# Three first loads instead of two, and key products of the first channels per two batches, in a two-layer cross-attention kernel on eight cores

## The chip, the cores and the metric

The kernel runs on the 8 cores of one Trainium2 chip. Each core computes 4 of the 32 batches and there is no exchange between cores. The metric is the device time in microseconds of the slowest core. The engines of a core are named as in the profile: PE (TensorE matmul), PEld (TensorE weight load), DVE (VectorE), ACT (ScalarE), POOL (GpSimd) and SP (SyncE, which only issues transfers here).

## The reference, cut to what matters

Per batch there are 64 tokens `x` (latents of the first layer) and 64 tokens `ctx`, each with 256 channels. The first layer is an attention whose keys and values come from both sets of tokens and whose queries come from `x` alone, then an output product, a normalisation, and a two-layer MLP with gelu. The second layer is an attention of `x` against `ctx` with 8 heads.

```python
h = jnp.concatenate([x, latents], axis=1)          # 128 tokens, 256 channels
q = (latents @ q_w + q_b).reshape(b, k_len, NH, DH)
kv = (h @ kv_w + kv_b).reshape(b, p + k_len, NH, DH, 2)
kmat, v = (kv[..., 0], kv[..., 1])
attn = jnp.einsum('bkhd,bnhd->bhkn', q, kmat) / DH  # masked, softmax, times v
...
out = jax.nn.gelu(out @ mlp_w1 + mlp_b1) @ mlp_w2 + mlp_b2
```

The change touches only the computation of `kmat` (and how `h` and the key half of `kv_w` come on chip). All of this is in f32.

## The kernel before, in words

Every engine works through a list of steps written out by hand (`ORDER`, lines 31 to 67). A step waits on semaphores for what it needs (`plan()`, lines 97 to 202, says what that is), issues its instructions and counts up the semaphore of its engine. Which of the 8 PSUM banks a product uses is a second hand-written list (`BANKS`). Nothing is reordered at run time: an engine whose next step isn't ready stands still.

SP issues all loads in one queue, in the order `h0 h1 sm wq msk wv ctx l1w w2 w1 xq wo2` (line 66), without a wait between them. `h0` and `h1` are the tokens transposed, channels on partitions: `h0` holds channels 0 to 127 of all 512 tokens (4 batches of 128) and, behind them in each row, the 256 output columns of the key weight for these channels. `h1` holds the same for channels 128 to 255. Each is 128 rows of 3 KB, 384 KB, and is written to `hk[0]` or `hk[1]` (lines 241 to 243). `sm` holds biases and small constants, `wq` the query weight, `msk` the mask, `wv` the value weight and an identity.

PE's list begins `K.1.0 K.0.0 K.0.1 Q.0 Q.1 K.1.1 s.0.0 s.0.1 V.0 ...`. Step `K.m.kt` (lines 398 to 404) is the product of output half `m` of the keys with channel half `kt` of all 512 tokens; `kt` 0 opens the sum in the bank of `K.m` and `kt` 1 closes it. `K.1.0` and `K.0.0` need only `h0`, `K.0.1` needs `h1`. `Q.m` (lines 405 to 413) is the query product over the 256 latent tokens, with both channel halves and `wq`. The f32 product of one step is run by PE as two records: each `K` step shows as two weight loads and two matmuls of 512 columns, and each `Q` step as four of 256 columns. `Ke.m` and `Qe.m` on DVE and ACT bring the keys and queries to SBUF; they need `sm`, and `Qe` the step `qs` (DVE, lines 612 to 619). The scores `s.c.m` need both, and the mask row that DVE makes in `mk` (line 610). After the scores come softmax, transposes, values, the MLP and the second layer.

Of the kernel before, what the change touches and what calls it, by code (L numbers as in the profile page):

```python
# [15 lines left out]
NB = BATCH // CORES  # L16
# [7 lines left out]
for _name, _count in (("qb", 2), ("kb", 2), ("vb", 2), ("b1", 8), ("pw", 2), ("gamma", 1), ("bo", 1),  # L24
# [5 lines left out]

ORDER = {
# [35 lines left out]
}  # L67
BANKS = (
    "K.1 s.1.0 t0.1.0 o.1 O.1 W1.0.1 avg.0 q1.0.1.0 S.6.1 t1.1.0 Y.0 t1.14.0",
# [27 lines left out]
def plan():  # L97
# [3 lines left out]
    def add(name, *key, after_=(), banks=(), empties=None):  # L101
        step = (name, *key)
        after[step], takes[step], gives[step] = [a for a in after_ if a], list(banks), empties
# [3 lines left out]
    add("mk", after_=[("msk",)])  # L107
    add("qs", after_=[("sm",)])
    for m in range(2):
        for kt in range(2):  # L110
            add("K", m, kt, after_=[(f"h{kt}",), ("K", m, 0) if kt else None], banks=[] if kt else [("K", m)])
        add("Ke", m, after_=[("K", m, 1), ("sm",)], empties=("K", m))
        add("Q", m, after_=[("h0",), ("h1",), ("wq",)], banks=[("Q", m)])
        add("Qe", m, after_=[("Q", m), ("qs",)], empties=("Q", m))
    for u in range(2):
        add("V", u, after_=[("h0",), ("h1",), ("wv",)], banks=[("V", u)])
        add("Ve", u, after_=[("V", u)], empties=("V", u))
    for c in range(2):
        for m in range(2):
            add("s", c, m, after_=[("Ke", m), ("Qe", m), ("mk",), ("s", c, 0) if m else None],  # L120
                banks=[] if m else [("s", c, r) for r in range(4)])
# [20 lines left out]
    for u in range(2):  # L142
        for k in range(4):
# [3 lines left out]
                banks=[] if k else [("W2", u)])  # L147
# [33 lines left out]
    for i in range(UNITS):  # L181
        n, hp = unit(i)
        p, ab = n // 2, n % 2
# [19 lines left out]

LOADS = ("h0", "h1", "sm", "msk", "wq", "wv", "ctx", "l1w", "xq", "wo2", "w1", "w2")


class Waits:
# [13 lines left out]
def build(nc, h0_d, h1_d, sm_d, msk_d, wq_d, wv_d, ctx_d, l1w_d, xq_d, wo2_d, w1_d, w2_d, out_d):  # L223
    with ExitStack() as es:
# [6 lines left out]
        bank = [es.enter_context(nc.psum_tensor(f"bank{i}", [128, 512], F32)) for i in range(8)]  # L231
# [7 lines left out]


        hk = [sb(f"hk{kt}", [128, 768]) for kt in range(2)]
        hT = [x[:, 0:512].rearrange("p (b t) -> p b t", b=NB) for x in hk]
        wk = [x[:, 512:768] for x in hk]
        wq, wvi = sb("wq", [128, 2, 256]), sb("wvi", [128, 640])
        wv = wvi[:, 0:512].rearrange("p (k n) -> p k n", k=2)
        ident = wvi[:, 512:640]
        mski = sb("mski", [128, NB, 64], I32)
        wo2 = sb("wo2", [128, 512 + SMW - SM_FIRST])
        wo = wo2[:, 0:512].rearrange("p (k n) -> p k n", k=2)
        w1, w2 = sb("w1", [128, 2, 1024]), sb("w2", [128, 8, 256])  # L250
        xq, yy = sb("xq", [128, 1024]), sb("yy", [128, 2, 256])
# [18 lines left out]
        l1w = sb("l1w", [128, 1280])  # L270
# [6 lines left out]
        Vp = sb("Vp", [128, NB, 2, 512])  # L277
# [15 lines left out]
        place, before = {}, {}  # L293
# [6 lines left out]
        loads = {n: sem(f"d_{n}") for n in LOADS}  # L300
# [4 lines left out]
        pe_steps, dve_steps, act_steps, pool_steps = sems.values()  # L305
# [44 lines left out]
        @block.sync  # L350
        def _(e):
            w = Waits(e, covers)
            for name, *key in steps_of("SP"):
                if name in ("h0", "h1"):
                    kt = int(name[1])
                    e.dma_start(hk[kt][:, :], (h0_d, h1_d)[kt][:, :]).then_inc(loads[name], 16)
                elif name == "wq":
                    e.dma_start(wq[:, :, :], wq_d.rearrange("p (k n) -> p k n", k=2)).then_inc(loads["wq"], 16)
                elif name == "wv":
                    e.dma_start(wvi[:, :], wv_d[:, :]).then_inc(loads["wv"], 16)  # L360
                elif name == "msk":

                    e.dma_start(mski[0:128:32, :, :], msk_d.rearrange("p (b t) -> p b t", b=NB)).then_inc(loads["msk"], 16)
                elif name == "sm":
                    e.dma_start(small[:, :], sm_d[:, :]).then_inc(loads["sm"], 16)
                elif name == "l1w":
                    e.dma_start(l1w[:, :], l1w_d[:, :]).then_inc(loads["l1w"], 16)
                elif name == "ctx":
                    e.dma_start(CX[:, :, :], ctx_d.rearrange("c (n s) -> c n s", n=NB)).then_inc(loads["ctx"], 16)
                elif name == "xq":  # L370
                    e.dma_start(xq[:, :], xq_d[:, :]).then_inc(loads["xq"], 16)
                elif name == "wo2":
                    e.dma_start(wo2[:, :], wo2_d[:, :]).then_inc(loads["wo2"], 16)
                elif name == "w1":
                    e.dma_start(w1[:, :, :], w1_d.rearrange("p (k n) -> p k n", k=2)).then_inc(loads["w1"], 16)
                elif name == "w2":
                    e.dma_start(w2[:, :, :], w2_d.rearrange("p (k n) -> p k n", k=8)).then_inc(loads["w2"], 16)
                elif name == "out":
                    p, = key
                    w.wait_ge(*done("fin", p))  # L380
                    e.dma_start(out_d[2 * p:2 * p + 2].rearrange("b c s -> (b c) s"), y1[:, p, :]).then_inc(d_out, 16)
            e.wait_ge(d_out, 16 * NP)

        @block.tensor
        def _(e):
            w = Waits(e, covers)

            def mm(out, lhsT, rhs, start, stop):
                return e.matmul(out, lhsT, rhs, start=start, stop=stop, skip_group_check=True)  # L389
# [7 lines left out]
            for name, *key in steps_of("PE"):  # L397
                if name == "K":
                    m, kt = key
                    if kt == 0:  # L400
                        take(("K", m))
                    w.wait_ge(loads[f"h{kt}"], 16)
                    mm(bank[place["K", m]][:, :], wk[kt][:, m * 128:(m + 1) * 128], hT[kt][:, :, :],
                       kt == 0, kt == 1).then_inc(pe_steps, 1)
                elif name == "Q":
                    m, = key
                    pb, = take(("Q", m))
                    w.wait_ge(loads["h0"], 16)
                    w.wait_ge(loads["h1"], 16)
                    w.wait_ge(loads["wq"], 16)  # L410
                    for kt in range(2):
                        t = mm(pb[:, 0:256], wq[:, kt, m * 128:(m + 1) * 128], hT[kt][:, :, 64:128], kt == 0, kt == 1)
                    t.then_inc(pe_steps, 1)
                elif name == "V":
                    u, = key
                    pb, = take(("V", u))
                    w.wait_ge(loads["h0"], 16)
                    w.wait_ge(loads["h1"], 16)
                    w.wait_ge(loads["wv"], 16)
                    for i in range(2):  # L420
                        for kt in range(2):
                            t = mm(pb[:, i * 256:(i + 1) * 256], hT[kt][:, 2 * u + i, :], wv[:, kt, :],
                                   i == 0 and kt == 0, kt == 1)
                    t.then_inc(pe_steps, 1)
                elif name == "s":

                    c, m = key
                    if m == 0:
                        take(*(("s", c, r) for r in range(4)))
                    pb = [bank[place["s", c, r]] for r in range(4)]  # L430
# [3 lines left out]
                    for r in range(4 if m == 0 else 0):  # L434
                        z = slice(32 * r, 32 * r + 1)
                        mm(pb[r][:, :].rearrange("p (m b t) -> p m b t", b=2, m=2)[:, :, :, 0:64], onesb[z, :],
                           mrow[z, 2 * c:2 * c + 2, :].unsqueeze(1).to_broadcast([1, 2, 2, 64]), True, False)
                    for i in range(2):
                        j, b = 2 * m + i, 2 * c + i
                        for r in range(4):  # L440
                            z = slice(32 * r, 32 * r + 32)
                            t = mm(pb[r][:, j * 128:(j + 1) * 128], QD[z, m, b, :, :], kT[z, m, b, :], False, j == 3)
                    t.then_inc(pe_steps, 1)
                elif name == "t0":
                    c, r = key
                    w.wait_ge(*done("snp", c, r))
                    w.wait_ge(loads["wv"], 16)
                    pb, = take(("t0", c, r))
                    for j in range(4):
                        t = e.transpose(pb[:, j * 128:(j + 1) * 128], E0[c][:, r, j, :], ident)  # L450
                    t.then_inc(pe_steps, 1)
                elif name == "o":
                    c, = key
                    pb, = take(("o", c))
                    for x in lasts(*(("te", c, r) for r in range(4)), ("Ve", c)):
                        w.wait_ge(*x)
                    for j in range(4):
                        m, b = j // 2, 2 * c + j % 2
                        for r in range(4):
                            t = mm(pb[32 * r:32 * r + 32, j * 128:(j + 1) * 128],  # L460
                                   vv[:, b, 128 * m + 32 * r:128 * m + 32 * r + 32], PT0[c][:, r, j, :], j == 0, j == 3)
                    t.then_inc(pe_steps, 1)
                elif name == "O":
                    u, = key
                    pb, = take(("O", u))
                    w.wait_ge(loads["wo2"], 16)
                    w.wait_ge(*done("o1", u))
                    for kt in range(2):
                        t = mm(pb[:, 0:256], AO[:, kt, 2 * u:2 * u + 2, :], wo[:, kt, :], kt == 0, kt == 1)
                    t.then_inc(pe_steps, 1)  # L470
                elif name == "y":
                    u, = key
                    pb, = take(("y", u))
                    w.wait_ge(*done("yn", u))
                    for kt in range(2):
                        t = e.transpose(pb[:, kt * 128:(kt + 1) * 128], yy[:, u, kt * 128:(kt + 1) * 128], ident)  # L476
                    t.then_inc(pe_steps, 1)
                elif name == "W1":
                    u, k = key
                    pb, = take(("W1", u, k))  # L480
                    w.wait_ge(*done("ye", u))
                    w.wait_ge(loads["w1"], 16)
                    for i in range(2):
                        m = 2 * k + i
                        for kt in range(2):
                            t = mm(pb[:, i * 128:(i + 1) * 128], w1[:, kt, m * 128:(m + 1) * 128],
                                   ynT[:, kt, u * 128:(u + 1) * 128], i == 0 and kt == 0, kt == 1)
                    t.then_inc(pe_steps, 1)
                elif name == "W2":
                    u, k = key  # L490
# [4 lines left out]
                    for m in (2 * k, 2 * k + 1):  # L495
                        t = mm(bank[place["W2", u]][:, 0:256], hm[:, m, u * 128:(u + 1) * 128], w2[:, m, :],
                               m == 0, m == 7)
                    t.then_inc(pe_steps, 1)
                elif name == "WS":


                    pb = take(("WS", 0), ("WS", 1))
# [10 lines left out]
                elif name == "k1":  # L513

                    p, m = key
# [515 lines left out]
```

## Time and profile before

| what | value |
|---|---|
| median of 3 runs | 105.94 us (105.86 to 106.05) |
| profiled execution, device time of the slowest core | 105.93 us |
| its span, first to last instruction, slowest core (core 1) | 103.7 us |
| spans of the 8 cores | 101.9 to 103.7 us |
| PE busy, share of the span | 95.1 us, 92% |
| DVE, ACT, POOL busy | 78.6, 74.1, 41.5 us |

The device time of the profiled execution is 2.2 us more than its span; that part lies around the first and last instruction. In the views below, times are from the start of the core's own span. A core's first instruction, not a common clock, is its zero. "Busy" of PE counts modelled ends of pipelined matmuls, so the starts of the records are the better measure of its pace. The view of granted TensorE clock gives 1.000 for every core over the span.

### The profile page before, as it was taken

The numbers are of one execution on the slowest core, as the hardware profiler recorded it, in microseconds if no ns is written. First come the engines' busy times: TensorE is split into PE (matmuls) and PEld (weight loads), VectorE is DVE, ScalarE is ACT, GpSimd is POOL, SyncE is SP. The second block draws the span as 40 slices with busy tenths as digits, with TensorE's granted clock in tenths as the row PEclk, the third lists the DMA queues.
The fourth block names the chain that finished last, engine by engine and source line by source line (L and its number), as shares of the span: only waits on it lengthen the run. The fifth ranks groups of instructions, "written<-read, shape, count | busy, mean of one in ns | idle before, by whom it ended". The sixth has DMA issues, their size and how long they took to land.

```text
span 103.7 us, 2309 instructions; the slowest of 8 cores (101.9 to 103.7 us)
## 1 busy us (share of the span) xinstructions
PE 95.1 (92%) x860; PEld 71.6 (69%) x860; DVE 78.6 (76%) x171; ACT 74.1 (71%) x267; POOL 41.5 (40%) x46
## 2 busy tenths in 40 slices
PE   0299999999989999999999989999999999999990
PEld 0134678973755499897787877758696969868750
DVE  0026549999879995056799999999989899899901
ACT  0004439999979855337999999998899599993700
POOL 1000000848953020002002996569666398199200
PEclk9999999999999999999999999999999999999999
DMA  1999999920000000000000000000000000001001
GB/s 17 293 240 290 336 288 335 342 102 2 0 0 9 0 0 0 6 0 0 0 0 0 6 0 0 3 0 0 6 0 0 0 0 6 0 0 38 19 0 51
DMA packets 1890, 6.19 MB, mean 60 GB/s; under 512 B 340, under 2 KB 600, under 8 KB 1624
## 3 DMA queue, kind: packets, MB, share of 16 engines
q1 hardware_dynamic: 1880, 6.05, 18.7%
q8 instruction: 7, 0.11, 0.5%
q14 instruction: 3, 0.02, 0.1%
HBM read 5.79 MB, written 0.26 MB: 58 GB/s over the span
## 4 chain that ended last, share of the span: by engine, by line
PE 73%; ACT 12%; DVE 9%; DMA 4%; issue 1%
PE bank L389 59%; PE bank L575 13%; ACT probs L813 11%; DMA hk<-in_h 4%; DVE nm L756 3%; DVE probs L657 2%; DVE probs L768 1%; DVE nm L647 1%; ACT kT L792 1%; PE bank L450 1%; PE bank L476 1%; DVE probsT L775 1%; ACT Vp L882 1%; DVE y L781 0%; DVE X L680 0%
## 5 line engine op out<-in xcount | busy, mean ns | idle before, releaser
L942 POOL TENSOR_TENSOR probs<-probs,rs 128x512 f32<-128x512 f32 x27 | 29.4, 1115 | 17.9 <-DVE rs L763 17.9
L891 ACT ACTIVATE probs<-bank,nm 128x256 f32<-128x256 f32 x64 | 29.6, 487 | 1.8 <-DVE nm L756 1.6
L756 DVE TENSOR_REDUCE nm<-bank 128x2 f32<-128x512 f32 x32 | 20.6, 677 | 0.9 <-PE bank L389 0.8
L575 PE MATMUL bank<-wvi,probs 128*128 128x128 f32 x128 | 16.3, 278 | 0.5 <-ACT probs L891 0.2
L575 PEld LDWEIGHTS bank<-wvi,probs 128*128 128x128 f32 x128 | 13.8, 141 | 2.7 <-issue 1.2
L389 PE MATMUL bank<-probsT,Vp 128*64 128x256 f32 x128 | 15.4, 385 | 0.0
L918 POOL TENSOR_TENSOR probs<-probs,rs 128x512 f32<-128x512 f32 x6 | 6.2, 1040 | 19.9 <-DVE rs L653 19.9
L891 ACT ACTIVATION_READ_ACCUMULATOR probs<-bank,nm 128x1 f32 x64 | 14.0, 218 | 0.0
L813 ACT ACTIVATE probs<-bank,nm 128x128 f32<-128x128 f32 x32 | 11.2, 432 | 1.7 <-DVE nm L647 1.7
L389 PEld LDWEIGHTS bank<-probsT,Vp 128*64 128x64 f32 x128 | 8.6, 136 | 4.9 <-issue 1.0
L899 ACT COPY probsT<-bank 128x512 f32<-128x512 f32 x16 | 9.0, 594 | 3.2 <-PE bank L575 3.2
L389 PE MATMUL bank<-hk 128*128 128x512 f32 x8 | 6.5, 964 | 4.5 <-DMA hk<-in_h 4.5
L775 DVE COPY probsT<-bank 128x512 f32<-128x512 f32 x16 | 10.4, 679 | 0.2
L389 PE MATMUL bank<-k1h,q1h 64*128 64x256 f32 x64 | 10.0, 307 | 0.0
L389 PE MATMUL bank<-k1l,q1h 64*128 64x256 f32 x64 | 9.1, 279 | 0.0
L389 PE MATMUL bank<-k1h,q1l 64*128 64x256 f32 x64 | 9.1, 278 | 0.0
L813 ACT ACTIVATION_READ_ACCUMULATOR probs<-bank,nm 128x1 f32 x32 | 8.7, 273 | 0.0
L856 ACT ACTIVATE hm<-bank,small 128x128 f32<-128x128 f32 x16 | 4.6, 370 | 5.1 <-PE bank L389 5.1
L389 PE MATMUL bank<-ynT,w 128*128 128x128 f32 x64 | 8.0, 279 | 0.0
L389 PEld LDWEIGHTS bank<-ynT,w 128*128 128x128 f32 x64 | 7.5, 192 | 0.3 <-issue 0.3
L389 PEld LDWEIGHTS bank<-k1h,q1h 64*128 64x128 f32 x64 | 6.2, 186 | 2.2 <-DVE nm L756 0.8
L389 PE MATMUL bank<-w,hm 128*128 128x256 f32 x32 | 7.6, 386 | 0.0
(95 smaller groups left out, 159.2 us busy)
## 6 DMA issues: line engine op xcount, KB each, us to landing
w<-in_w SPq DMA_DIRECT2D x2, 1024.0 KB, 13.6
hk<-in_h SPq DMA_DIRECT2D x2, 384.0 KB, 4.7
l1w<-in_l1w SPq DMA_DIRECT2D x1, 640.0 KB, 9.3
wo<-in_wo SPq DMA_DIRECT2D x1, 576.0 KB, 17.1
CX<-in_ctx SPq DMA_DIRECT2D x1, 512.0 KB, 7.1
xq<-in_xq SPq DMA_DIRECT2D x1, 512.0 KB, 16.5
wvi<-in_wv SPq DMA_DIRECT2D x1, 320.0 KB, 6.0
wq<-in_wq SPq DMA_DIRECT2D x1, 256.0 KB, 6.3
```

Of the source, the lines that this page charges most:

```text
L389: return e.matmul(out, lhsT, rhs, start=start, stop=stop, skip_group_check=True)
L450: t = e.transpose(pb[:, j * 128:(j + 1) * 128], E0[c][:, r, j, :], ident)
L575: t = e.transpose(pb[:, a:a + 128], probs[:, ring(i, j), qh, kh * 128:(kh + 1) * 128], ident)
L657: e.tensor_tensor(E0[c][:, r, :, :], E0[c][:, r, :, :], rs0[:, c, 4 * r:4 * r + 4].unsqueeze(2).to_broadcast([128, 4, 128]), ALU.mult).the ...
L756: e.tensor_reduce(nm1[:, ring(i, j), :], bank[place["S", i, j]][:, :].rearrange("p (q t) -> p q t", q=2), AX.X, ALU.max, negate=True).then ...
L775: e.tensor_copy(probsT[:, ring(i, j), :, :], bank[place["t1", i, j]][:, :].rearrange("p (k q) -> p k q", k=2)).then_inc(dve_steps, 1)
L813: t = e.activation(E0[c][:, r, j, :], bank[place["s", c, r]][:, j * 128:(j + 1) * 128], ACT.Exp, bias=nm0[:, c, k:k + 1], scale=1.0, accum ...
L856: t = e.activation(hm[:, m, u * 128:(u + 1) * 128], bank[place["W1", u, k]][:, i * 128:(i + 1) * 128], ACT.Gelu_apprx_tanh, bias=sm("b1")[ ...
L891: t = e.activation(probs[:, k, qh, :], bank[place["S", i, j]][:, qh * 256:(qh + 1) * 256], ACT.Exp, bias=nm1[:, k, qh:qh + 1], scale=1.0, ...
L899: e.copy(probsT[:, ring(i, j), :, :], bank[place["t1", i, j]][:, :].rearrange("p (k q) -> p k q", k=2)).then_inc(act_steps, 1)
L918: e.tensor_tensor(E0[c][:, r, :, :], E0[c][:, r, :, :], rs0[:, c, 4 * r:4 * r + 4].unsqueeze(2).to_broadcast([128, 4, 128]), ALU.mult).the ...
L942: e.tensor_tensor(probs[:, k, :, :], probs[:, k, :, :], rs1[:, k, :].unsqueeze(2).to_broadcast([128, 2, 256]), ALU.mult).then_inc(pool_ste ...
```

## The change

Row layout of `h0` and `h1`: the key weight now stands first in each row and the tokens behind it. The load of the first channels is issued in two: `h0` takes columns 0 to 511 of the row (key weight, tokens of batches 0 and 1; 256 KB) and a new load `h2` takes columns 512 to 767 (tokens of batches 2 and 3; 128 KB). `h2` stands between `h0` and `h1` in SP's queue and has its own semaphore. `h1` stays one load of 384 KB.

On PE the steps `K.1.0` and `K.0.0` now cover 256 columns each (batches 0 and 1), and new steps `K.1.2` and `K.0.2` the 256 others, once `h2` is there. The list begins `K.1.0 K.0.0 K.1.2 K.0.2 K.0.1 Q.0 Q.1 K.1.1`. `K.m.1` stays one product of 512 columns. `Q` and `V` name `h2` among their waits. Nothing else in the lists or banks is changed.

```diff
 "PE":
-        "K.1.0 K.0.0 K.0.1 Q.0 Q.1 K.1.1 s.0.0 s.0.1 V.0 WS ...
+        "K.1.0 K.0.0 K.1.2 K.0.2 K.0.1 Q.0 Q.1 K.1.1 s.0.0 s.0.1 V.0 WS ...
 "SP":
-        "h0 h1 sm wq msk wv ctx l1w w2 w1 xq wo2 out.0 out.1",
+        "h0 h2 h1 sm wq msk wv ctx l1w w2 w1 xq wo2 out.0 out.1",
...
-            add("K", m, kt, after_=[(f"h{kt}",), ("K", m, 0) if kt else None], banks=[] if kt else [("K", m)])
+        add("K", m, 0, after_=[("h0",)], banks=[("K", m)])
+        add("K", m, 2, after_=[("h2",), ("K", m, 0)])
+        add("K", m, 1, after_=[("h1",), ("K", m, 2)])
...
-        hT = [x[:, 0:512].rearrange("p (b t) -> p b t", b=NB) for x in hk]
-        wk = [x[:, 512:768] for x in hk]
+        hT = [x[:, 256:768].rearrange("p (b t) -> p b t", b=NB) for x in hk]
+        wk = [x[:, 0:256] for x in hk]
...
-                if name in ("h0", "h1"):
-                    kt = int(name[1])
-                    e.dma_start(hk[kt][:, :], (h0_d, h1_d)[kt][:, :]).then_inc(loads[name], 16)
+                if name == "h1":
+                    e.dma_start(hk[1][:, :], h1_d[:, :]).then_inc(loads[name], 16)
+                elif name in ("h0", "h2"):
+                    z = slice(0, 512) if name == "h0" else slice(512, 768)
+                    e.dma_start(hk[0][:, z], h0_d[:, z]).then_inc(loads[name], 16)
...
-                    mm(bank[place["K", m]][:, :], wk[kt][:, m * 128:(m + 1) * 128], hT[kt][:, :, :],
-                       kt == 0, kt == 1).then_inc(pe_steps, 1)
+                    pb, c = bank[place["K", m]], slice(m * 128, (m + 1) * 128)
+                    if kt == 1:
+                        mm(pb[:, :], wk[1][:, c], hT[1][:, :, :], False, True).then_inc(pe_steps, 1)
+                    else:
+                        mm(pb[:, kt * 128:kt * 128 + 256], wk[0][:, c], hT[0][:, kt:kt + 2, :], kt == 0,
+                           False).then_inc(pe_steps, 1)
```

The two arrays given to the device are laid out to match (`kvw` columns ahead of `hT` columns).

## Rows read from the trace of the kernel before

**Rows 1.** Spans of the cores: us, mean granted TensorE clock
```profile
core 1: 103.7 us, clock 1.000
...
core 3: 102.4 us, clock 1.000
...
core 5: 101.9 us, clock 1.000
```

**Rows 2.** Chain that ended last, core 1, in order: start, length, what
```profile
0.73 3.71 DMA hk<-in_h
...
4.49 8.25 PE bank L389 x16
...
12.76 0.70 ACT kT L792
```

**Rows 3.** Timeline of PE, core 1: start us, us, instructions, idle before
```profile
4.49 5.49 PE L389 MATMUL bank<-hk 128*128 128x512 f32 x6 [4.49 <-DMA hk<-in_h]
9.77 2.10 PE L389 MATMUL bank<-hk,wq 128*128 128x256 f32 x8
11.70 1.02 PE L389 MATMUL bank<-hk 128*128 128x512 f32 x2
```

**Rows 4.** Timeline of PE, core 5
```profile
3.79 4.51 PE L389 MATMUL bank<-hk 128*128 128x512 f32 x6 [3.79 <-DMA hk<-in_h]
8.14 1.89 PE L389 MATMUL bank<-hk,wq 128*128 128x256 f32 x8
9.86 1.02 PE L389 MATMUL bank<-hk 128*128 128x512 f32 x2
```

**Rows 5.** Timeline of PE, core 3
```profile
4.37 4.49 PE L389 MATMUL bank<-hk 128*128 128x512 f32 x6 [4.37 <-DMA hk<-in_h]
...
10.43 1.02 PE L389 MATMUL bank<-hk 128*128 128x512 f32 x2
```

**Rows 6.** Timeline of weight loads, core 1
```profile
7.21 0.34 PEld L389 LDWEIGHTS bank<-hk 128*128 128x128 f32 x1 [0.52 <-DMA hk<-in_h]
...
8.92 0.34 PEld L389 LDWEIGHTS bank<-hk,wq 128*128 128x128 f32 x1 [0.52 <-DMA wq<-in_wq]
```

**Rows 7.** Timeline of weight loads, core 7, 8.9 to 9.8 us
```profile
9.30 0.76 PEld L389 LDWEIGHTS bank<-hk,wq 128*128 128x128 f32 x2 [0.52 <-issue]
```

**Rows 8.** Timeline of SP's queue, core 1: start us, us, transfer issued
```profile
0.73 0.84 SPq L356 DMA_DIRECT2D hk<-in_h  x2
1.62 0.42 SPq L365 DMA_DIRECT2D small<-in_sm  x1
2.09 0.43 SPq L358 DMA_DIRECT2D wq<-in_wq  x1
```

**Rows 9.** Tile hk, core 1: issue to landing of its two loads
```profile
DMA to landing us min/median/max: 3.7/4.7/5.7
```

**Rows 10.** Transfers, core 1: KB each, median us to landing
```profile
wq<-in_wq SPq DMA_DIRECT2D x1, 256.0 KB, 6.3
...
small<-in_sm SPq DMA_DIRECT2D x1, 18.0 KB, 5.5
```

**Rows 11.** Stretches of core 1: engines' busy us, PEclk, DMA share, GB/s
```profile
1.75:2.00 0.25, 0.00 (x0) 0.00 (x0) 0.00 (x0) 0.00 (x0) 0.00 (x0) 1.00 0.40 61
...
3.25:3.50 0.25, 0.00 (x0) 0.00 (x0) 0.00 (x0) 0.00 (x0) 0.00 (x0) 1.00 1.04 418
...
4.00:4.25 0.25, 0.00 (x0) 0.00 (x0) 0.00 (x0) 0.00 (x0) 0.00 (x0) 1.00 0.78 270
...
5.00:5.25 0.25, 0.25 (x1) 0.00 (x0) 0.00 (x0) 0.00 (x0) 0.00 (x0) 1.00 0.40 77
...
1.75:4.44 2.69, 0.00 (x0) 0.00 (x0) 0.00 (x0) 0.00 (x0) 0.00 (x0) 1.00 0.75 236
```

**Rows 12.** Timeline of DVE and ACT, core 1: their first instructions
```profile
7.12 0.17 DVE L622 TENSOR_SCALAR zb<-small 128x2 f32<-128x2 f32 x1 [7.12 <-DMA small<-in_sm]
...
8.03 1.28 ACT L804 ACT_TABLE_LOAD   x1 [8.03 <-DVE qbs L618]
```

More of the change, by code:

```diff
@@ L109, in plan @@
     for m in range(2):
-        for kt in range(2):
-            add("K", m, kt, after_=[(f"h{kt}",), ("K", m, 0) if kt else None], banks=[] if kt else [("K", m)])
+        add("K", m, 0, after_=[("h0",)], banks=[("K", m)])
+        add("K", m, 2, after_=[("h2",), ("K", m, 0)])
+        add("K", m, 1, after_=[("h1",), ("K", m, 2)])
         add("Ke", m, after_=[("K", m, 1), ("sm",)], empties=("K", m))
-        add("Q", m, after_=[("h0",), ("h1",), ("wq",)], banks=[("Q", m)])
+        add("Q", m, after_=[("h0",), ("h2",), ("h1",), ("wq",)], banks=[("Q", m)])
         add("Qe", m, after_=[("Q", m), ("qs",)], empties=("Q", m))
     for u in range(2):
-        add("V", u, after_=[("h0",), ("h1",), ("wv",)], banks=[("V", u)])
+        add("V", u, after_=[("h0",), ("h2",), ("h1",), ("wv",)], banks=[("V", u)])
         add("Ve", u, after_=[("V", u)], empties=("V", u))
@@ L202, in plan @@
     return after, takes, gives
-LOADS = ("h0", "h1", "sm", "msk", "wq", "wv", "ctx", "l1w", "xq", "wo2", "w1", "w2")
+LOADS = ("h0", "h2", "h1", "sm", "msk", "wq", "wv", "ctx", "l1w", "xq", "wo2", "w1", "w2")
 class Waits:
@@ L408, in _ @@
                     w.wait_ge(loads["h0"], 16)
+                    w.wait_ge(loads["h2"], 16)
                     w.wait_ge(loads["h1"], 16)
@@ L417, in _ @@
                     w.wait_ge(loads["h0"], 16)
+                    w.wait_ge(loads["h2"], 16)
                     w.wait_ge(loads["h1"], 16)
@@ L1012 @@
         cores.append({
-            "h0": np.concatenate([hT[c, :, :512], kvw[:128, :, 0]], axis=1),
-            "h1": np.concatenate([hT[c, :, 512:], kvw[128:, :, 0]], axis=1),
+            "h0": np.concatenate([kvw[:128, :, 0], hT[c, :, :512]], axis=1),
+            "h1": np.concatenate([kvw[128:, :, 0], hT[c, :, 512:]], axis=1),
             "sm": asc(small[:, :SM_FIRST]), "msk": msk, "wq": rows(L0_xattn_q_w),
```

2 rows, old and new, of the table ORDER are left out of this document.

## The prediction

> **What bounds the kernel now.** I read the spans of the cores first. The slowest core has 103.7 us and the fastest 101.9 [rows 1], with one program on all, so something differs by 1.8 us between cores. The chain of waits of core 1 says where to look: it opens with 3.71 us of waiting for the first load of `hk` (issued at 0.73, there at 4.44), and from 4.49 it is PE without a gap for 8.25 us, through all key and query products and the first scores [rows 2]. So the first load stands on the chain with its full length, and whatever brings it in earlier moves the start of PE's work.
>
> Next the timelines of PE on single cores, to see whether a shift at the start reaches the end. The mark is the start of `K.1.1`, the last key product: 11.70 on core 1, 10.43 on core 3, 9.86 on core 5 [rows 3 to 5]. From there to the end of the span it is 103.7 - 11.70 = 92.0, 102.4 - 10.43 = 92.0 and 101.9 - 9.86 = 92.0. Three cores that pass the mark up to 1.84 us apart need the same time behind it. Two things follow. A shift of the mark is a shift of the end, one for one; and no load behind the mark binds, for core 5 gets by with its loads although it asks for all of them 1.84 us sooner.
>
> What spreads the mark is the start (4.49, 4.37 and 3.79) and PE's pace. On core 1 the six records of the first three `K` steps start at 4.49 and the next group at 9.77; the first waits 0.16 for its weights (second weight load starts that much later than the first), so a record of 512 columns takes (9.77 - 4.49 - 0.16)/6 = 0.853 us. The `Q` records of 256 columns on core 5 take (9.86 - 8.14)/8 = 0.215, which for 512 would be 0.43: half [rows 3, 4]. So PE starts at the lower of its two levels, 1.2 GHz, and comes to 2.4 GHz after some time of unbroken work, although the mean granted clock of the row reads 1.000 [rows 1]. On core 3, started at 4.37, the mark comes 6.06 us after the start, on core 5 6.07, on core 1 7.21 [rows 3 to 5]: the rise comes at another distance from the start on each core, and the slowest core is one with a late start and a late rise.
>
> **The change part by part.** Only core 1's times are used for the sum, since it ends last.
>
> 1. *`h0` is 128 KB smaller* (131 thousand bytes). Removed are the last bytes of each row's transfer. The rate of core 1's DMA engines is 61 GB/s in the first quarter microsecond in which bytes move, 418 at 3.25 and 270 at 4.00, just ahead of the landing; over 1.75 to 4.44 the mean is 236 [rows 11]. The saved bytes cost 131/418 = 0.31 us at the best rate, 131/270 = 0.49 at the rate before the landing, 131/236 = 0.56 by the mean. From the other side it is nothing, if the landing is set by an engine that starts late and not by bytes: the slow first stretch doesn't shrink with the rows. I take 0.30, by the 418 row, since in steady flow one row's bytes go at that pace and the slow start stays as it is. So `h0` lands at 4.14 instead of 4.44 and PE starts at 4.19.
>
> 2. *Four records of 512 columns become eight of 256.* The columns are the same: at the lower level 4 x 0.853 = 3.41 us before, 8 x 0.427 = 3.41 after. What could grow is the weight load, which now comes twice as often: it takes 0.34 us at that level [rows 6], and must fit under a record of 0.427. On core 7 two loads of `Q`, with 256 columns per record, reach over 0.76 us, which is one spacing of 0.43 and one load of 0.34 [rows 7]; so they stand hidden at a spacing of 0.43. Cost 0. If a load did not lie under a record, the four more would cost 4 x 0.34 = 1.36 us; the spacing on core 7 excludes that, so I keep 0 as the value and as the upper end.
>
> 3. *A wait for `h2` ahead of `K.1.2`*, with everything of PE behind it. PE reaches it at 4.19 + 0.16 + 4 x 0.427 = 6.06, and wants its weights loaded (0.34) by then, so `h2` by 5.72. Its bytes end where those of `h0` ended before, at about 4.44, or with its issue 0.45 later at most at 4.9 [rows 9, 8]. Hidden, with 0.8 to 1.3 us in hand. Cost 0.
>
> 4. *One more issue on SP.* Two issues of `hk` take 0.84, and `sm` and `wq` follow at 1.62 and 2.09 [rows 8]; so an issue takes 0.42 to 0.47, and every later transfer is issued 0.45 later. Their landing moves by somewhere from 0 (the DMA engines are the bound: the bytes ahead of each are the same) to 0.45.
>  - `h1` before: issued at 1.15, landed 5.7 later, at 6.85 [rows 9]. `K.0.1` needs it: its first matmul would start at 4.35 + 8 x 0.427 = 7.76, and its weights must be under way at 7.42. With 0 to 0.45 added `h1` lands at 6.85 to 7.30. Hidden, with 0.1 to 0.6 in hand. This is the thinnest cover of all.
>  - `wq` before: 2.09 + 6.3 = 8.39 [rows 8, 10]; after at most 8.84. `Q.0` before began at 9.77, now at 9.47, so it wants `wq` by 9.13. Hidden, 0.3 in hand. On cores whose clock rises early it would wait; they end up to 1.8 us sooner [rows 1] and don't count.
>  - `sm` before: DVE starts on it at 7.12, ACT's table load behind it runs from 8.03 to 9.31 [rows 12]. After at most 7.57 and 9.76. The first query drain on ACT comes behind `Q.0`, which is over no earlier than 9.47 + 4 x 0.215 = 10.3. Hidden.
>  - `msk`, `wv`, `ctx`, `l1w` and the rest: with `K.1.1` on core 5 at 9.86 none of them binds, while on core 1 it will stand at 11.4; 0.45 is less than the 1.5 between. Cost 0.
>
> Sum: -0.30 (h0 earlier) + 0 + 0 + 0 = -0.30 us at PE's start, and if the rise of the clock comes at the same distance from the start, the same at `K.1.1` and at the end. Against the profiled execution 105.93 (span 103.7, 2.2 around it) that is 105.63; against the median of 105.94 it is 105.64. The profiled run lies within 0.01 of the median, so I give 105.64.
>
> **The rivals.**
>
> *Smaller or no effect of the smaller load.* The landing is set by engines that start late: for it speaks that core 1's DMA engines begin at 61 GB/s against 418 later, and that the mean up to the landing is 236 [rows 11], and that cores with the same bytes start PE at 3.79 and 4.49 [rows 3, 4], a difference that bytes do not explain. Against it speaks that behind the slow start the engines are full, at a share near 1. Gain 0 to 0.15: about 105.87.
>
> *The rise of the clock stays at its place.* If on the slowest core the rise doesn't move with PE's start, then the 0.30 us gained are 0.30 us at half pace, which are worth 0.15: 105.79. For it: cores 3 and 5 reach the mark 6.06 and 6.07 after the start and core 1 7.21 [rows 3 to 5], so the distance is not fixed. Against it: what sets the time is the slowest of eight cores, and if the place of the rise is drawn anew in each execution its worst draw lies at a fixed distance from the start, and the full 0.30 comes. The Trainium skill, "TensorE: Matmul & The Clock Gate", Part 1, states that the window in which the activity is judged is free-running and isn't reset by the kernel's start; by that rule a single core with a given window keeps its rise and gains 0.15, and the spread between cores in this trace agrees with it.
>
> *A larger gain.* If the bytes saved go at 270 GB/s or less, 0.45 to 0.5 comes off: 105.47.
>
> *Slower: `h1` comes late and PE stands in front of `K.0.1`.* The mechanism is the extra issue, and the extra row pieces, ahead of `h1` in a queue whose rate sinks to 77 GB/s at 5.00 [rows 11], while `h1` is under way. If that sinking falls on more of `h1`'s bytes, it lands late. The point from which it decides: from 7.42 on each 0.1 us is 0.1 on PE; with 7.72, 0.87 later than before, the gain is eaten; the time is above that of before beyond it. With `h1` 1.15 later, at 8.0, it is 0.3 slower: 106.22. For it: the cover is 0.1 us where the full 0.45 arrives. Against it: the bytes ahead of `h1` are the same, so the likeliest shift is 0.1. The Trainium skill, "DMA: Bandwidth & Descriptors", Rules for kernel authors, advises to coalesce small transfers into one large one, which speaks on this side; the two `hk` loads of this trace, issued 0.4 apart, land 2.4 apart, so here it is the bytes and not a fixed part per transfer that separate them.
>
> **How the numbers follow.** Chances: forecast (-0.30) 0.45; small or no effect 0.20; the rise stays 0.15; larger gain 0.08; slower 0.12. A measurement of this kernel can tell about 0.2%, 0.21 us, from no change: the three runs of before lie 0.19 apart. So below 105.73 is faster: nine tenths of the forecast (0.40), the larger gain (0.08) and a fifth of the case where the rise stays (0.03), together 0.51. Above 106.15 is slower: 0.10 of the 0.12, and 0.01 from the rest, 0.11. The other 0.38 is the same. The range: low end 105.35, which takes in most of the larger gain (0.5 off and the scatter of runs); high end 106.10, which takes in all cases of no effect with their scatter and the mild part of the late `h1`. About 0.15 is left out.
>
> **What would show it.** Right: on each core the first matmul starts some 0.3 sooner, around 3.5 to 4.2; eight records of 256 columns follow with no idle time before `K.1.2` or `K.0.1`; the span minus the start of `K.1.1` is again 92.0; DVE's first instruction is 0 to 0.45 later. Step 1 is wrong if first matmuls start where they did. Step 2 is wrong if the spacing of the new records at the lower level is above 0.43. Steps 3 and 4 are wrong if a weight load of `K.1.2`, `K.0.1` or `Q.0` on the slowest core is released by a DMA after an idle time larger than the 0.5 of an ordinary gap. The forecast as a whole is wrong if the 92.0 changes, which would mean that a later load or another order behind the scores counts after all.

## The result, and the profile after

The changed kernel takes 105.65 us (median of 20 runs) against 105.94 us before (20 runs): ratio 0.9968, 95% interval 0.9953 to 0.9984, so 0.17 to 0.50 us faster. Repeated in a later comparison (`e11` below) it took 105.57 against 105.97, ratio 0.9980 (0.9956 to 1.0004). Ratios leave out three of the 20 executions of the changed kernel, at 106.97 to 107.36, in each of which a single core was 1.5 to 1.9 us behind the next. Such executions count all the same: in the plain mean over all 20 the gain is 0.12 us (105.94 to 105.82), less than half of what the medians say. A core that fell behind in this way, in an execution of `e11`, is read at the end.

Spans of the cores, as in [rows 1]: us, mean granted TensorE clock.

```profile
core 0: 102.0 us, clock 1.000
core 1: 103.3 us, clock 1.000
...
core 6: 103.2 us, clock 0.999
```

The start of PE on core 1, the slowest again, which answers to [rows 3], and the weight loads [rows 6]:

```profile
3.57 3.78 PE L393 MATMUL bank<-hk 128*128 128x256 f32 x8 [3.57 <-DMA hk<-in_h]
7.67 2.05 PE L393 MATMUL bank<-hk 128*128 128x512 f32 x2 [0.32 <-DMA hk<-in_h]
9.54 1.90 PE L393 MATMUL bank<-hk,wq 128*128 128x256 f32 x8
11.28 1.02 PE L393 MATMUL bank<-hk 128*128 128x512 f32 x2
```

```profile
3.57 3.06 PEld L393 LDWEIGHTS bank<-hk 128*128 128x128 f32 x8 [3.57 <-DMA hk<-in_h]
7.67 0.50 PEld L393 LDWEIGHTS bank<-hk 128*128 128x128 f32 x2 [1.04 <-DMA hk<-in_h]
```

Three things are to be seen. The first matmul starts at 3.57. Eight records of 256 columns follow without a gap: at the spacing of 0.427 they end at 3.57 + 0.16 + 3.41 = 7.14. Then `K.0.1` begins at 7.67 and not at 7.14, released by the DMA of `hk`: 0.53 us lost in a wait that did not exist before. From `K.1.1` to the end it is again 103.3 - 11.28 = 92.0.

The chain shows the same, against [rows 2]: its first long piece is now the transfer of `h1`, issued at 1.62, and no longer that of `h0`.

```profile
1.62 6.00 DMA hk<-in_h
...
7.67 4.64 PE bank L393 x12
```

Core 1 again, three views against [rows 8, 9, 10, 12]: SP's queue, then the transfers (KB, us from issue to landing), then the first instruction of DVE.

```profile
0.73 0.84 SPq L360 DMA_DIRECT2D hk<-in_h  x2
1.62 0.42 SPq L357 DMA_DIRECT2D hk<-in_h  x1
2.09 0.43 SPq L369 DMA_DIRECT2D small<-in_sm  x1
```

```profile
hk<-in_h SPq DMA_DIRECT2D x1, 384.0 KB, 6.0
...
hk<-in_h SPq DMA_DIRECT2D x1, 256.0 KB, 2.8
wq<-in_wq SPq DMA_DIRECT2D x1, 256.0 KB, 5.8
hk<-in_h SPq DMA_DIRECT2D x1, 128.0 KB, 2.7
```

```profile
7.85 0.17 DVE L632 TENSOR_SCALAR zb<-small 128x2 f32<-128x2 f32 x1 [7.85 <-DMA small<-in_sm]
```

`h0` lands at 0.73 + 2.8 = 3.5, `h2` at 1.16 + 2.7 = 3.9, well ahead of need, and `h1` at 1.62 + 6.0 = 7.6 against 6.85 before. DVE's first instruction came from 7.12 to 7.85. The rate of core 1's DMA engines while `h1` is under way, against the 77 GB/s at 5.00 in [rows 11]:

```profile
3.00:3.25 0.25, 0.00 (x0) 0.00 (x0) 0.00 (x0) 0.00 (x0) 0.00 (x0) 1.00 0.81 266
...
4.50:4.75 0.25, 0.25 (x2) 0.16 (x1) 0.00 (x0) 0.00 (x0) 0.00 (x0) 1.00 0.55 34
4.75:5.00 0.25, 0.25 (x2) 0.17 (x1) 0.00 (x0) 0.00 (x0) 0.00 (x0) 1.00 0.18 74
```

One core of one execution says little about sizes here, since the same transfer starts PE anywhere between 3.6 and 4.5 before the change. Means over the eight cores of a profiled execution serve from here on. First matmul: 4.08 before, 3.80 after. `h1`'s landing: 6.19 before, 7.08 after (its issue plus its time to landing, eight cores).

Other cores meet the wait further on. Core 6 stands in front of `Q.0`, for `wq`, and with a span of 103.2 it ends only 0.1 before the slowest:

```profile
3.94 4.55 PE L393 MATMUL bank<-hk 128*128 128x256 f32 x10 [3.94 <-DMA hk<-in_h]
9.35 1.99 PE L393 MATMUL bank<-hk,wq 128*128 128x256 f32 x8 [0.86 <-DMA wq<-in_wq]
11.18 1.02 PE L393 MATMUL bank<-hk 128*128 128x512 f32 x2
```

The runs list the span of every core, which shows where the gain sits. Over 107 executions of the kernel before, the slowest core has a mean span of 103.69 and the fastest 102.10. Over 27 of the changed kernel (both comparisons) it is 103.41 and 102.23, and the mean of all cores went from 102.91 to 102.79. The slowest core won 0.28, the average core 0.12, and the fastest lost 0.13. The metric takes the slowest. Five more executions of the changed kernel took 106.97 to 108.10 us, each with one core 1.5 to 1.9 us behind the next. With them, over all 32, the slowest core has a mean span of 103.70, and nothing is left of the 0.28.

### The profile page after: what moved, and what is told of

Its sections match the earlier page's. It is cut to its first block, busy times and chain, and to the rows that moved or that the text cites. A ratio compares the mean times of both kernels' runs of the same rounds, so it can differ in the third digit from the quotient of the medians.

```text
span 103.3 us, 2318 instructions; the slowest of 8 cores (102.0 to 103.3 us)
## 1 busy us (share of the span) xinstructions
PE 95.3 (92%) x864; PEld 72.6 (70%) x864; DVE 78.6 (76%) x171; ACT 74.2 (72%) x267; POOL 41.5 (40%) x46
## 2 busy tenths in 40 slices
DMA packets 2034, 6.19 MB, mean 60 GB/s; under 512 B 356, under 2 KB 744, under 8 KB 1768
## 4 chain that ended last, share of the span: by engine, by line
PE 69%; ACT 12%; DVE 9%; DMA 6%; SPq 1%; issue 1%
PE bank L393 55%; PE bank L585 13%; ACT probs L823 11%; DMA hk<-in_h 6%; DVE nm L766 3%; DVE probs L667 2%; DVE probs L778 1%; SPq L360 1%; DVE nm L657 1%; ACT kT L802 1%; PE bank L460 1%; PE bank L486 1%; DVE probsT L785 1%; ACT Vp L892 1%; DVE y L791 0%
## 5 line engine op out<-in xcount | busy, mean ns | idle before, releaser
L393 PE MATMUL bank<-hk 128*128 128x256 f32 (+1 forms) x12 | 6.8, 723 | 3.9 <-DMA hk<-in_h 3.9
```

## The experiments

The theory: the chain starts with the landing of `h0`, the change shortens it by the time of 128 KB, and a shift of PE's start is a shift of the end; it pays with a later `h1`. The rivals: the gain is in the shorter PE records; the clock's rise stays at its place and halves the gain; what is late on `h1`'s side comes from the later issue, from the extra row pieces, or from the short rows of `sm` behind it. Each group of runs shares runs of the kernel before on its chip.

### Is it PE's start? `e1_split_only` and `e2_records_only`

`e1` keeps the three loads and gives PE its old products, `e2` keeps one `h0` and the new products.

```diff
# e1
-        "K.1.0 K.0.0 K.1.2 K.0.2 K.0.1 ...
+        "K.1.0 K.0.0 K.0.1 ...
...
+                    if kt == 0:
+                        w.wait_ge(loads["h2"], 16)
...
-                        mm(pb[:, kt * 128:kt * 128 + 256], wk[0][:, c], hT[0][:, kt:kt + 2, :], kt == 0, False)
+                        mm(pb[:, :], wk[0][:, c], hT[0][:, :, :], True, False)
# e2
-        "h0 h2 h1 sm ...
+        "h0 h1 sm ...
...
-                    z = slice(0, 512) if name == "h0" else slice(512, 768)
+                    z = slice(0, 768)
```

> Loads as in the changed kernel (h0 of 256 KB, h2 of 128 KB, h1), but PE multiplies in 512 columns as before and so waits for h0 and h2 ahead of its first matmul. Theory A (the gain is that PE starts on 2/3 of the bytes; the extra transfer costs through a later h1): first matmul where it was before (4.1 us as a mean of the cores, within 0.1), h1 lands near 7.1 as in the changed kernel, and since PE is 0.3 later at K.0.1 than there, it waits little; time 105.9 to 106.2. Rival B (the two transfers themselves are faster, or the layout is): first matmul near 3.8, time near 105.65.

> One load h0 of 384 KB as before (two loads in all for hk), but PE's products of the first channels in eight records of 256 columns as in the changed kernel. Theory A: no effect, 105.94 within 0.15, because the weight loads lie under the shorter records. Rival C (the gain comes from the shorter records, or they cost): 0.2 or more off 105.94 in either direction.

Measured: `e1` 106.05 against 105.85, ratio 1.0022 (1.0002 to 1.0042); first matmul 4.39 in the mean of the cores, `h1` 6.93. `e2` 105.97 against 105.85, ratio 1.0005 (0.9981 to 1.0029).

`e1`'s time and the landing of `h1` are as the theory said, its first matmul was expected within 0.1 of 4.1 and came 0.3 later, because `h2` is issued 0.43 behind `h0` and lands behind it. So the split by itself costs 0.2. Between `e1` and the changed kernel only PE's use of the loads differs: the first matmul moves by 4.39 - 3.80 = 0.59 and the ratios by 0.0054, which is 0.57 us, give or take 0.3 by the two intervals. The shorter records by themselves are free within 0.3 us either way; they are no source of gain.

### Does a shift of the start count in full? `e10_all_issued_later`

```diff
-        "h0 h1 sm wq msk wv ...
+        "msk h0 h1 sm wq wv ...
```

> The kernel before with the 4-row mask transfer issued first: h0 and every transfer after it is issued about 0.65 later. Theory A (the landing of h0 is the start of the chain and a shift of it is a shift of the end): the first matmul 0.6 to 0.7 later and the time 0.6 to 0.7 slower, 106.5. Rival I (the rise of the clock stays where it is, so a shift of the start counts half): 0.3 to 0.35 slower, 106.2.

Measured: 106.73 against 105.97, ratio 1.0099 (1.0067 to 1.0131), so 0.71 to 1.39 slower. The mask's issue moved `h0`'s from 0.73 to 1.44, and the first matmul, mean of the cores, from 4.08 to 4.94, by 0.86. Core 5, its slowest with 104.4 us:

```profile
5.17 5.49 PE L389 MATMUL bank<-hk 128*128 128x512 f32 x6 [5.17 <-DMA hk<-in_h]
10.45 2.01 PE L389 MATMUL bank<-hk,wq 128*128 128x256 f32 x8
12.30 1.02 PE L389 MATMUL bank<-hk 128*128 128x512 f32 x2
```

Its 104.4 - 12.30 is 92.1. A shift of 0.86 in the one profiled execution costs 0.76 by the medians and 1.05 by the ratio, over six executions. Half of the shift, 0.43, lies outside the interval. The rival by which the rise stays falls for the slowest of eight cores. The traces show how that fits with a rise that differs from core to core: the distance from the first matmul to `K.1.1` runs from 5.87 us (core 6) to 7.47 (core 2) before the change, and from 5.80 (core 2) to 7.47 (core 0) in `e10`. The largest of the eight distances stayed, so the slow end moved with PE's start.

### What makes `h1` late? `e7_late_h1_issue`, `e4_h2_on_act`, `e3_sm_behind_wq`, `e5_sm_in_h1`, `e6_before_sm_in_h1`

```diff
# e7, on the kernel before
-        "h0 h1 sm wq msk wv ...
+        "h0 msk h1 sm wq wv ...
# e4, on the changed kernel: SP skips h2
+            e.dma_start(hk[0][:, 512:768], h0_d[:, 512:768]).then_inc(loads["h2"], 16)   # first in ACT's program
# e3
-        "h0 h2 h1 sm wq msk ...
+        "h0 h2 h1 wq sm msk ...
# e5 on the changed kernel, e6 on the kernel before: sm has no transfer, its 36 columns end the rows of h1
+        hk1 = sb("hk1", [128, 768 + SM_FIRST])
...
+        small = hk1[:, 768:768 + SM_FIRST]
```

> The kernel before with the 4-row mask transfer issued between h0 and h1: h1 and sm are issued 0.64 to 0.7 later with only 4 rows more ahead of them. Theory F (a later issue makes h1 late): h1 lands 0.6 to 0.9 later, near 6.9. Rival E (pieces of h0 and h2): h1 lands no more than 0.2 later. PE wants it at 7.5, so the time stays at 105.94 within 0.2 in both cases.

> The changed kernel with h2 issued by ACT, idle at that time, at its very start: SP issues h1 and all that follows 0.47 earlier, as before the change, with the same row pieces. Theory F (the later issue makes h1 late): h1 lands at 6.2 to 6.4, and the time is 105.4 to 105.6 unless h0 is held up by h2 beside it. Rival E (the pieces do it): h1 stays near 7.0. If h2 runs beside h0 and takes its share, first matmuls go back to 4.1 and the time to 105.9.

> The changed kernel with wq issued ahead of sm (128 rows of 144 B). In the changed kernel h1 lands at 7.1 (mean of cores) against 6.2 before, though its issue is only 0.47 later. Theory D (the short rows of sm right behind h1 hold up its landing): h1 lands at 6.6 or earlier, no wait in front of K.0.1, time 105.45 to 105.6. Rival E (the extra row pieces and the later issue do it, whatever follows): h1 stays near 7.1; wq is 0.4 earlier, sm 0.4 later; time 105.6 to 105.8.

> The changed kernel with the 36 constants of sm appended to the rows of h1 (3216 B instead of 3072) and no transfer of its own: one issue and 128 short rows fewer. Theory D (short rows behind h1 hold up its landing): h1 lands near 6.5, wq 0.5 earlier too, no waits in front of K.0.1 or Q.0, time 105.4 to 105.6. Rival E (pieces of h0 and h2, and the issue): h1 stays near 7.1 and the time near 105.65.

> The kernel before with sm appended to the rows of h1. There h1 was in time already (landed 6.2, wanted 7.5), so both theories expect no change on the slowest cores: 105.94 within 0.15. If this is faster by 0.2 or more, what follows h1 (wq, sm) binds on more cores than the profile shows.

Measured, means over eight cores of each profiled execution:

| run | `h1` issued | issue to landing | landing | first matmul | time, this / before | ratio (95%) |
|---|---|---|---|---|---|---|
| before | 1.16 | 5.03 | 6.19 | 4.08 | | |
| changed | 1.62 | 5.46 | 7.08 | 3.80 | 105.65 / 105.94 | 0.9968 (0.9953 to 0.9984) |
| e7 | 1.86 | 4.80 | 6.66 | 4.23 | 105.91 / 105.81 | 1.0004 (0.9989 to 1.0020) |
| e4 | 1.17 | 5.44 | 6.61 | 4.04 | 105.81 / 105.85 | 1.0000 (0.9977 to 1.0024) |
| e3 | 1.62 | 5.66 | 7.28 | 3.81 | 106.11 / 105.85 | 1.0026 (0.9991 to 1.0062) |
| e5 | 1.63 | 5.90 | 7.53 | 3.80 | 105.54 / 105.81 | 0.9980 (0.9951 to 1.0010) |
| e6 | 1.16 | 5.53 | 6.69 | 4.15 | 105.82 / 105.81 | 0.9998 (0.9979 to 1.0016) |

Both the later issue and the pieces count. With the issue 0.70 later and 4 rows more ahead of it (`e7`) `h1` lands 0.47 later. With the issue where it was and the pieces ahead of it (`e4`) it lands 0.42 later. Scaled to the 0.46 of the change the first gives 0.31, and 0.31 + 0.42 = 0.73 of the 0.89 measured. Neither pure rival was right. The sizes rest on single executions, so the others of each kind matter: from issue to landing `h1` takes 5.03, 4.84 (`e2`), 4.80 (`e7`), 5.03 (`e9`) and 5.00 (`e10`) without the extra 128 pieces, and 5.46, 5.31 (`e1`), 5.66 (`e3`), 5.44 (`e4`), 5.53 (`e11`) and 5.06 (`e8`) with them. The means are 4.94 and 5.41. An additional transfer as such doesn't lengthen it: `e7` has one too, of 4 rows.

`e4` also answers whether `h2` can be had without SP's issue. ACT's issue runs at the same time as SP's, and `h0` then shares the DMA engines from the first byte. On core 1 it lands 3.9 us after its issue (KB, us to landing):

```profile
hk<-in_h SPq DMA_DIRECT2D x1, 384.0 KB, 5.7
hk<-in_h SPq DMA_DIRECT2D x1, 256.0 KB, 3.9
hk<-in_h ACTq DMA_DIRECT2D x1, 128.0 KB, 4.1
```

First matmul back at 4.04, gain gone. The Trainium skill, "DMA: Bandwidth & Descriptors", section "Issuing engines are not separate DMA queues", says that transfers issued from several engines run on the same DMA engines and interleave, and that only the issue time is saved. The trace agrees: `h1` is issued at 1.17 and not at 1.62, but `h0` lands later, and the first matmul comes at 4.04 and not at 3.80.

The short rows of `sm` are not what holds `h1` up: behind `wq` (`e3`) they leave `h1` at 7.28. And `e3` is no faster but, by its median, 0.26 slower, which neither theory expected, though the interval takes in no change. The median comes from two kinds of executions: six lie at 105.33 to 105.80, and six at 106.43 to 107.48, with one core 1.0 to 1.8 us behind the next. What threw these cores back is in no trace of `e3`. The profiled execution is one of the first six, and its slowest core, core 0, shows a new wait that costs it some 0.4 (from `K.1.1` to the end it is 103.6 - 11.18 = 92.4):

```profile
9.52 0.17 DVE L632 TENSOR_SCALAR zb<-small 128x2 f32<-128x2 f32 x1 [9.52 <-DMA small<-in_sm]
...
10.43 1.28 ACT L814 ACT_TABLE_LOAD   x1 [10.43 <-DVE qbs L628]
...
11.46 0.75 DVE L647 TENSOR_SCALAR kT<-bank,small 128x512 f32<-128x512 f32 x1
...
12.84 0.29 PE L393 MATMUL bank<-mrow,onesb 1*128 1x256 bf16 x4 [0.64 <-DVE kT L647]
```

The constants land at 9.5, DVE's small steps and the mask row (1.2 us) come behind them, the keys' drain behind those, and PE stands 0.64 in front of the scores. Against the changed kernel `sm` lands 1.1 us later in the mean of the cores, and on this core its cover is used up.

Carrying `sm` in `h1`'s rows saves an issue and 128 short rows, yet `h1` lands later, on the changed kernel (7.53) and on the kernel before (6.69): the expected 6.5 was wrong, and so was its rival's 7.1. In `e5` PE waits 0.73 us in front of `K.0.1` on core 0, and still the median is 0.27 below before; but the interval takes in no change, and five of the 11 executions took 106.49 to 107.90. Why rows of 3216 B land half a microsecond later than rows of 3072 B stays open.

### What does the late `h1` cost? `e8_after_no_h1_wait`, `e9_before_no_h1_wait`, `e11_changed_again`

```diff
# e8; e9 does the same on the kernel before
-                        mm(pb[:, :], wk[1][:, c], hT[1][:, :, :], False, True)   # waits for h1
+                        mm(pb[:, :], wk[0][:, c], hT[0][:, :, :], False, True)   # waits for h2
```

> The changed kernel with both products K.m.1 read from hk[0] (the first channels again, so the keys lack the other channel half): PE no longer waits for h1 until Q.0; loads, sizes and counts are the same. Theory G (the late h1 takes back part of the gain also on the slowest cores): 0.1 to 0.3 faster than the changed kernel, 105.35 to 105.5. Rival H (the slowest cores are those with a late rise of the clock, which seldom wait for h1): same as the changed kernel within 0.1.

> The same edit on the kernel before (K.m.1 from hk[0], keys lack the other channel half). h1 was in time there, so all theories expect no change, within 0.15 of the kernel before. It is the control for the run on the changed kernel.

> The changed kernel once more, on the chip of these runs, so that the three others are compared with it beside the same runs of before. 0.2 to 0.35 faster than before.

Measured against the same runs of before (105.97): `e8` 105.49, ratio 0.9969 (0.9942 to 0.9995); `e9` 105.84, ratio 1.0008 (0.9988 to 1.0028); `e11` 105.57, ratio 0.9980 (0.9956 to 1.0004). The wait for `h1` takes back 0.08 by the medians and 0.12 by the ratios, and an interval of some 0.3 us is around either. So in most executions it costs little on the slowest core, and whether little is nothing or 0.2 isn't settled. Two things make this a poor measure of what all the late loads cost. The first is that in two of the 12 executions of `e11` one core fell far behind, and in none of the 12 of `e8`. The plain means, which count them in full, are 105.88 and 105.51, 0.37 apart; with such small counts it stays open how much of that is the wait. The second is that part of the wait is only moved: with no wait at `K.0.1` PE waits for `wq` in front of `Q.0`, core 0 of `e8`, its slowest, for 1.45 us and core 1 for 0.48. On core 0 the constants also landed late, at 8.61, and from `K.1.1` to the end it is 103.4 - 11.16 = 92.2. Here are cores 0 and 1:

```profile
3.48 4.42 PE L393 MATMUL bank<-hk 128*128 128x256 f32 x10 [3.48 <-DMA hk<-in_h]
9.36 1.97 PE L393 MATMUL bank<-hk,wq 128*128 128x256 f32 x8 [1.45 <-DMA wq<-in_wq]
...
3.56 5.24 PE L393 MATMUL bank<-hk 128*128 128x256 f32 x10 [3.56 <-DMA hk<-in_h]
9.27 1.97 PE L393 MATMUL bank<-hk,wq 128*128 128x256 f32 x8 [0.48 <-DMA wq<-in_wq]
```

### Further the same way: `e12_h0_192kb`

```diff
-        wk = [x[:, 0:256] for x in hk]
+        wk = [hk[0][:, 384:512], hk[0][:, 0:128]]
...
-                    z = slice(0, 512) if name == "h0" else slice(512, 768)
+                    z = slice(0, 384) if name == "h0" else slice(384, 768)
...
+                    if kt == 0 and m == 0:
+                        w.wait_ge(loads["h2"], 16)
```

> The changed kernel with the split moved: h0 is 192 KB (key weight of output half 1 and the tokens of batches 0 and 1), h2 is 192 KB (key weight of half 0 and the tokens of batches 2 and 3). K.1.0 needs h0 alone, K.0.0, K.1.2 and K.0.2 need h2. Theory A (the slowest core follows the landing of h0 one for one, at the rate of the bytes): first matmul another 0.15 earlier than in the changed kernel, h2 in time; 0.15 faster than the changed kernel, 0.45 faster than before, near 105.4. Rival J (beyond this point the start of the DMA engines sets the landing, or a wait for h1 takes the rest): no faster than the changed kernel, 105.55 to 105.7.

Measured: ratio 0.9982 (0.9948 to 1.0017), no better than the changed kernel as far as it can be told, and the plain median over all 12 executions is 106.35 against 105.85, since in five of them one or two cores fell behind (106.81 to 107.83) and a sixth took 119.69. It is no improvement. The first matmul came at 3.68, 0.12 earlier than in the changed kernel's first profiled execution, but others with that kernel's `h0` had it at 3.67 to 3.96. What was gained there was lost behind it. Core 2 stands in front of `K.0.1` and again in front of `Q.0`:

```profile
3.53 3.78 PE L398 MATMUL bank<-hk 128*128 128x256 f32 x8 [3.53 <-DMA hk<-in_h]
7.65 1.13 PE L398 MATMUL bank<-hk 128*128 128x512 f32 x2 [0.33 <-DMA hk<-in_h]
9.79 1.56 PE L398 MATMUL bank<-hk,wq 128*128 128x256 f32 x6 [1.02 <-DMA wq<-in_wq]
```

On this core the start of the chain has been shortened to where the next two loads are the bound.

## Why the prediction was right, and which steps were not

105.64 was forecast and 105.65 measured. Two steps of the sum missed in opposite directions, so the agreement to 0.01 is partly luck; in the plain mean of all executions the gain is 0.12 and not the 0.30 of the forecast.

*What bounds the kernel.* Right. The landing of `h0` starts the chain, and 92.0 us from `K.1.1` to the end held in every run whose constants arrived in time (core 1 after: 103.3 - 11.28; core 5 of `e10`: 104.4 - 12.30). `e10` shows the one-for-one from the other side.

*Step 1, `h0` lands 0.30 earlier.* Right in mechanism, a little small. Mean first matmul over the profiled executions with a first load of 384 KB (before, `e2`, `e6`, `e7`, `e9`): 4.08, 4.20, 4.15, 4.23, 4.19, mean 4.17. With 256 KB (changed, `e3`, `e5`, `e8`, `e11`): 3.80, 3.81, 3.80, 3.67, 3.96, mean 3.81. That is 0.36, 131 thousand bytes at 364 GB/s, between the 418 and 270 of [rows 11]. The rival of a gain of 0 to 0.15 falls. Core 1 alone moved by 0.92, since its engines moved 205 GB/s at 2.00 after the change and 25 before it: the slow first stretch, which the step took to stay as it is, is not the same in every execution. A sum checked on that core would have been badly misread.

*Step 2, records free.* Right: `e2`, and the spacing of 0.427 on core 1.

*Step 3, `h2` in time.* Right: landed at 3.9 on core 1, needed at about 5.1.

*Step 4, later loads hidden.* This step failed. "The likeliest shift is 0.1", at most 0.45, was said of `h1`; it was 0.89 in the mean, twice the upper bound, and 0.77 on core 1, and PE waited for it. The working allowed an issue's 0.45 on top of an unchanged time from issue to landing. That time itself grew with 128 row pieces more ahead of `h1`, by 0.43 in the changed kernel and by 0.41 in `e4`, where the issue did not move. The bytes ahead were the same, and I took that as the bound on the pieces' effect; it isn't. `sm` missed its bound too: 7.85 against "at most 7.57". The rival with the late `h1` described what happened, place and sinking rate included (34 GB/s at 4.50), but overrated its price. By its rule a shift of 0.87 eats the gain, and the mean shift was 0.89. It took the wait of core 1 for that of the slowest core of any execution, but in the trace after the change only two of the eight cores stand clearly in front of `K.0.1`, core 1 (first matmul at 3.57, 0.53 us lost) and core 4 (3.43). The cores that start late find `h1` there or nearly so. `e8` puts the toll of this wait on the slowest core near 0.1 in most executions.

*The cores with an early rise.* It was said that they would wait for `wq` and "don't count". This failed too. Core 6 rose early, waited 0.86 and ended 0.1 before the slowest, and core 4 of `e11` (last section) rose early, waited 1.82 and was the slowest by 1.9. In most executions it holds: there the fastest core lost 0.13 and the slowest won 0.28.

*The rival "the rise stays at its place".* Wrong for the metric, by `e10`. It rested on single cores, and the slowest of eight is another quantity. The Trainium skill, "TensorE: Matmul & The Clock Gate", Part 1, states that the window is free-running and isn't reset by the kernel's start. The trace agrees in that the distance from the first matmul to `K.1.1`, with the same work in it, is 5.87 us on one core and 7.47 on another.

## What to carry to other kernels

Where the first transfer starts the chain, cut it to what the first products need, and price the cut by its bytes at the rate seen just before the landing. Then give every transfer behind it two shifts, one for the added issue (0.46 here) and one as large again for the added row pieces, and hold each against its cover before the cut. Where the time is that of the slowest of several cores, look at the spread of their spans: an edit can move the slow end and the average by different amounts, and only runs of many executions show it. Look at the mean of all of them beside the median: here executions in which one core fell back took the gain away again.

## What the runs showed of the hardware

*Row pieces cost more than their bytes.* Cutting 128 rows of 3072 B into pieces of 2048 and 1024 B lengthened the next transfer's time from issue to landing from 5.03 to 5.46 us, though it begins behind the same bytes; over the profiled executions listed with `e7` it is 4.94 against 5.41 (five and six of them). Whether it is the number of pieces or their size that counts stays open.

*A wait in the warm-up can throw the clock back.* In the profiled execution of `e11` core 4 has a span of 105.9, with 103.3 or less on five of its neighbours. Its PE, and the busy time and granted clock of stretches (columns as in [rows 3] and [rows 11]):

```profile
3.44 3.65 PE L393 MATMUL bank<-hk 128*128 128x256 f32 x8 [3.44 <-DMA hk<-in_h]
7.64 1.13 PE L393 MATMUL bank<-hk 128*128 128x512 f32 x2 [0.55 <-DMA hk<-in_h]
10.59 3.50 PE L393 MATMUL bank<-hk,wq 128*128 128x256 f32 x8 [1.82 <-DMA wq<-in_wq]
```

```profile
8.00:9.70 1.70, 0.77 (x2) 0.00 (x0) 0.79 (x7) 0.17 (x1) 0.00 (x0) 1.00 1.06 342
9.70:11.50 1.80, 0.91 (x2) 0.82 (x3) 0.71 (x3) 1.12 (x1) 0.00 (x0) 0.65 0.99 358
11.50:13.00 1.50, 1.50 (x5) 1.14 (x5) 1.18 (x3) 0.30 (x1) 0.00 (x0) 0.50 1.12 376
13.00:14.00 1.00, 1.00 (x5) 0.83 (x4) 0.00 (x0) 0.72 (x2) 0.00 (x0) 0.67 0.97 335
```

PE started early (3.44), rose early, stood 0.55 for `h1` and 1.82 for `wq`, and the granted clock went from 1.00 to 0.50 (1.2 GHz) just as `Q.0` could begin: its eight records take 3.50 us instead of 1.89. Core 7 of `e12` shows the same behind a wait of 1.50 for `wq` and ends at 105.2. A wait of nearly that length doesn't always do it: core 0 of `e8` stood 1.45 for `wq`, and its eight records then took 1.97. A core with a mean clock of 0.983 or 0.984 and a span above 105 appears in one of 20 and one of 12 executions of the changed kernel, in three of 12 of `e12`, and in none of the 109 of the kernel before that ran beside the experiments. In the other three of the five executions of the changed kernel with a core far behind, that core's mean clock is 0.997 to 0.999, and no trace shows what held it up. The median and the ratio don't show this price of the change; with such small counts its frequency is only roughly known.
